# Moving the residual add of a triangle block to GpSimd, one normalisation pass to VectorE, and doubling the end buffers

## The diff under test

The tensors `x1` and `x2` between the stages now carry 4096 times their value (`XS = SA * SW`). The stage that makes `x1` leaves out its `DESCALE`; the group norms of `x1` and `x2` take an epsilon larger by `XS * XS`; the LSTM stage multiplies its residual by `1 / XS` in the instruction that adds it. With both addends at one scale, the residual add is a plain `tensor_tensor`. For the images before the last it moves from VectorE to GpSimd, where it alternates with the low halves; these run two tiles ahead of the adds. VectorE's statistics follow two tiles behind `outer` in place of one. In the first image the float32 normalisation `xn` is a `tensor_scalar` on VectorE and not an activation on ScalarE. The last image's output uses four slots in place of two for the residual (the two of `xin`, which are free by then, and the two of `xr`) and four for the result (two of `xo`, two in a part of `xh`), in an unrolled loop.

```diff
+XS = SA * SW
+DESCALE = 1.0 / XS
...
-            group_norm_coefficients(nc, n, stats1, coef, SA, first_loads)
+            group_norm_coefficients(nc, n, stats1, coef, SA, GN_EPS * XS * XS, first_loads)
...
+        ENDS = 4
+        spare = xh[:, 0:4 * PT * TILE].bitcast(F32)
+        end_xr = [xin[:, 0, :], xin[:, 1, :], xr[:, 0, :], xr[:, 1, :]]
+        end_xo = [xo[:, 0, :], xo[:, 1, :], spare[:, 0:PT * TILE], spare[:, PT * TILE:2 * PT * TILE]]
...
             @block.sync
...
+                for m in range(NL):
+                    sp.wait_ge(x2_done, (B - 1) * TILES + (m + 1) * PT)
+                    sp.dma_start(end_tiles(x2, m), halves_of(end_xo[m % ENDS])).then_inc(end_stored[m % ENDS], 16)
+                    if m + ENDS < NL:
+                        load_end(m + ENDS)
...
             @block.gpsimd
             def _(pool):
-                with pool.Fori(0, B * NB) as i:
+                def low(b, i, tt):
+
+                    T = b * TILES + (i * (2 * PT) + tt)
+                    pool.wait_ge(hi_done, T + 1)
+                    pool.wait_ge(xn_done, T + 1)
+                    nc.gpsimd.tensor_tensor(plane_tile(xl, i, tt), halves_of(xn[:, tt, :]),
+                                            plane_tile(xh, i, tt), ALU.subtract).then_inc(lo_done, 1)
+
+                def add(b, i, tt):
+
+                    k, u = divmod(tt, PT)
+                    if u == 0:
+                        pool.wait_ge(r_in[k], b * (16 * NB) + i * 16 + 16)
+                    pool.wait_ge(o_done, b * TILES + (i * (2 * PT) + tt + 1))
+                    nc.gpsimd.tensor_tensor(slot_tile(xo, k, u), slot_tile(xo, k, u), slot_tile(xr, k, u),
+                                            ALU.add).then_inc(x2_done, 1)
+
+                def rows(b, i, ahead):
+
                     for tt in range(2 * PT):
...
+                        if tt < PT:
+                            low(b, i, tt + PT)
+                        elif ahead:
+                            low(b, i + 1, tt - PT)
+                        add(b - 1, i, tt)
 
                 with pool.Fori(0, NB) as i:
                     for tt in range(2 * PT):
-                        gated(i, tt)
+                        low(0, i, tt)
+                with pool.Fori(1, B) as b:
+                    for tt in range(PT):
+                        low(b, 0, tt)
+                    with pool.Fori(0, NB - 1) as i:
+                        rows(b, i, True)
+                    rows(b, NB - 1, False)
...
             @block.scalar
             def _(act):
-                def hi(b, i, k, start=False):
+                def hi(b, i, k, start=False, own=False):
...
-                        nc.scalar.activation(halves_of(xn[:, k * PT + u, :]), slot_tile(xin, k, u), ACT.Identity,
-                                             bias=shift, scale=scale).then_inc(xn_done, 1)
+                        if not own:
+                            nc.scalar.activation(halves_of(xn[:, k * PT + u, :]), slot_tile(xin, k, u), ACT.Identity,
+                                                 bias=shift, scale=scale).then_inc(xn_done, 1)
...
-                def add(b, i, tt):
+                def stat(b, i, tt):
 
                     T = b * TILES + (i * (2 * PT) + tt)
-                    k, u = divmod(tt, PT)
-                    if u == 0:
-                        dve.wait_ge(r_in[k], b * (16 * NB) + i * 16 + 16)
-                    dve.wait_ge(o_done, T + 1)
-                    nc.vector.scalar_tensor_tensor(slot_tile(xo, k, u), slot_tile(xo, k, u), DESCALE, slot_tile(xr, k, u),
-                                                   ALU.mult, ALU.add).then_inc(x2_done, 1)
...
+                    k, u = divmod((tt - 2) % (2 * PT), PT)
+                    dve.wait_ge(x2_done, T - 1)
+                    nc.vector.bn_stats(st[:, bass.ds(T - 2, 1), :].rearrange("c a s -> c (a s)"),
                                        slot_tile(xo, k, u)).then_inc(st_done, 1)
 
                 def leave(b, i, tt, start):
+                    if not start:
+                        dve.wait_ge(st_done, b * TILES + (i * (2 * PT) + (tt - 3)))
                     outer(b, i, tt)
-                    if not (start and tt == 0):
+                    if not (start and tt < 2):
                         stat(b, i, tt)
-                    add(b, i, tt)
...
+                def first_norm(i, k, start):
+
+                    if not start:
+                        dve.wait_ge(lo_done, i * (2 * PT) + (k - 1) * PT)
+                    dve.wait_ge(x_in[k], i * 16 + 16)
+                    for u in range(PT):
+                        nc.vector.tensor_scalar(halves_of(xn[:, k * PT + u, :]), slot_tile(xin, k, u), coef[:, 0, 0:1],
+                                                coef[:, 0, 1:2], ALU.mult, ALU.add).then_inc(xn_done, 1)
...
+                        if first:
+                            first_norm(i, 0, start)
+                            first_norm(i, 1, start)
...
+                    nc.vector.tensor_tensor(end_tile(end_xo, m, u), end_tile(end_xo, m, u), end_tile(end_xr, m, u),
+                                            ALU.add).then_inc(x2_done, 1)
...
-                    nc.vector.tensor_tensor(xout[:, k, r, cols], hs[:, q, :], xres[:, k, r, cols],
-                                            ALU.add).then_inc(x3_rows, 1)
+                    nc.vector.scalar_tensor_tensor(xout[:, k, r, cols], xres[:, k, r, cols], 1.0 / XS, hs[:, q, :],
+                                                   ALU.mult, ALU.add).then_inc(x3_rows, 1)
```

More of the change, by code:

```diff
@@ L28 @@
 SW = 64.0
-DESCALE = 1.0 / (SA * SW)
+XS = SA * SW
+DESCALE = 1.0 / XS
 class Names:
@@ L67, in group_matrix, with group_norm_coefficients @@
                             pattern=[[GROUP, P // GROUP], [0, GROUP]], channel_multiplier=-1).then_inc(zeros_done, 1)
-def group_norm_coefficients(nc, n, stats, coef, gain, first_loads):
+def group_norm_coefficients(nc, n, stats, coef, gain, eps, first_loads):
     own = Names(nc, n.stage)
@@ L127, in _ @@
                                 pm[:, 0:B], pm[:, B:2 * B], mg, t,
-                                coef[:, :, 0], coef[:, :, 1], gain, GN_EPS)
+                                coef[:, :, 0], coef[:, :, 1], gain, eps)
 def rsqrt_and_shift(nc, link, to_root, from_root, mean_ps, second_ps, mg, t, scale_out, shift_out, gain, eps):
@@ L263, in leave @@
                                          acc[2 * k][:, :].rearrange("c (w m) -> c m w", w=4), ACT.Identity,
-                                         bias=bias[:, 0:1], scale=DESCALE).then_inc(out_done, 1)
+                                         bias=bias[:, 0:1]).then_inc(out_done, 1)
                     act.wait_ge(acc_done, 2 * t + 2)
@@ L268, in leave @@
                     nc.scalar.activation(into[:, :, 1:SK, 0:4], high[:, :, 0:SK - 1, :], ACT.Identity,
-                                         bias=bias[:, 0:1], scale=DESCALE)
+                                         bias=bias[:, 0:1])
                     nc.scalar.activation(into[:, :, 0, 0:4], high[:, :, SK - 1, :], ACT.Identity,
-                                         bias=bias[:, 0:1], scale=DESCALE).then_inc(out_done, 1)
+                                         bias=bias[:, 0:1]).then_inc(out_done, 1)
                     act.wait_ge(out_done, 2 * t + 2)
@@ L354, in _ @@
                 dve.wait_ge(summed, 1)
-                nc.vector.tensor_tensor(bias[:, :], acc[2 * DEPTH - 1][:, 0:1], bo[:, :], ALU.add).then_inc(bias_ready, 1)
+                nc.vector.tensor_scalar(bias[:, :], acc[2 * DEPTH - 1][:, 0:1], bo[:, 0:1], XS,
+                                        ALU.add, ALU.mult).then_inc(bias_ready, 1)
                 rest(1)
@@ L951, in stage_triangle, with end_tile @@
         PAIRS = B * NL
+        ENDS = 4
+        spare = xh[:, 0:4 * PT * TILE].bitcast(F32)
+        end_xr = [xin[:, 0, :], xin[:, 1, :], xr[:, 0, :], xr[:, 1, :]]
+        end_xo = [xo[:, 0, :], xo[:, 1, :], spare[:, 0:PT * TILE], spare[:, PT * TILE:2 * PT * TILE]]
+        end_in = [n.sem(f"end_in{k}") for k in range(ENDS)]
+        end_stored = [n.sem(f"end_stored{k}") for k in range(ENDS)]
+        def end_tile(slots, m, u):
+            return halves_of(slots[m % ENDS])[:, :, u * TILE // 2:(u + 1) * TILE // 2]
         with nc.Block() as block:
@@ L965, in load_r, with end_tiles, load_end @@
                     sp.dma_start(halves_of(xr[:, k, :]), dram_tiles(x1, i, k)).then_inc(r_in[k], 16)
+                def end_tiles(v, m):
+                    return dram_tiles(v, (B - 1) * NB + m // 2, m % 2)
+                def load_end(m):
+                    sp.dma_start(halves_of(end_xr[m % ENDS]), end_tiles(x1, m)).then_inc(end_in[m % ENDS], 16)
                 def store(i, k):
@@ L989, in _ @@
                     store(j, 0)
[L990 to L995, removed]
+                BEFORE = PAIRS // 2 - NB - 1
+                load_r(BEFORE, 0)
+                store(BEFORE - 1, 1)
+                load_r(BEFORE, 1)
```

(92 more changed lines are left out.)

## What the kernel has to compute

```python
a = jax.nn.sigmoid((x @ Wa1 + ba1) * (x @ Wa2 + ba2))
b = jax.nn.sigmoid((x @ Wb1 + bb1) * (x @ Wb2 + bb2))
...
g = jax.nn.sigmoid(x @ Wg + bg)
z = jnp.einsum('bikc,bkjc->bijc', a, b)
return g * (_ln(z, ln2_g, ln2_b) @ Wz + bz)
```

## Baseline

| what | value |
|---|---|
| time, median of 3 | 2774.8 us |
| profiled execution | 2765.01 us, span 2763.3 us |
| mean granted TensorE clock | 0.944 |
| triangle stage, first projection tiles to last output | about 795 to 1316 us of the span |
| first image projected | from 795 us; the first output tile (image 0, beside image 1) is at 899.3 us |
| a middle image, projection and triangle part | about 116 us |
| last image's output | 1247 to 1316 us |
| VectorE `outer` L1252, 128x512 | 743 ns mean, x96 |
| VectorE `stat` L1271, 128x512 | 681 ns mean, x124 |
| VectorE `multiply` L1285 / `ah` L1292 / `al` L1294, once per four tiles | 687 / 294 / 425 ns |
| ScalarE `xh` L1150 / gate L1163, 128x512 | 804 / 680 ns |
| ScalarE `half` L1170 / the two sigmoids L1176, L1179, once per four tiles | 581 / 409 / 406 ns |
| VectorE `add` L1263 waited for the DMA of `xr` | 33.7 us over the stage |
| GpSimd L1022 waited for the store of `xo` | 18.5 us |

### Profiler output for the unedited kernel

How to read it: one execution, slowest core, us unless ns; L and a number is a source line. 1 busy time by engine, 2 the same in 40 slices (tenths; PEclk the granted TensorE clock), 3 DMA queues, 4 the chain that set the end, 5 groups by cost and what they waited for, 6 DMA issues and landing times. The chain is left out here.

```text
span 2763.3 us, 49668 instructions
## 1 busy us (share of the span) xinstructions
PE 2393.1 (87%) x16276; PEld 1655.2 (60%) x16276; DVE 1906.2 (69%) x3652; ACT 1666.6 (60%) x3116; POOL 897.9 (32%) x956
## 2 busy tenths in 40 slices
PE   5999999678836767665699999999996999999999
PEld 1333333233314544443588888888885788888887
DVE  6666756566623878887477766677766777777777
ACT  3666666565657867763577777777775333333333
POOL 2222221000023424326333333333331444444444
PEclk9999999899968989886799999999998999999999
DMA  8788755899932757556433333333333233233231
GB/s 301 231 250 237 227 154 144 318 384 382 369 106 84 262 180 264 188 185 219 150 121 118 125 137 137 137 126 116 122 137 126 100 107 117 99 117 115 102 115 56
DMA packets 283657, 481.09 MB, mean 174 GB/s; under 512 B 15922, under 2 KB 149570, under 8 KB 269250
## 3 DMA queue, kind: packets, MB, share of 16 engines
q1 hardware_dynamic: 150066, 412.71, 42.2%
q10 hardware_dynamic: 133520, 67.51, 8.7%
HBM read 292.34 MB, written 168.95 MB: 167 GB/s over the span
## 5 line engine op out<-in xcount | busy, mean ns | idle before, releaser
L1505 PE MATMUL lstm_z<-lstm_hs,lstm_wr 128*128 128x256 f32 x2048 | 485.4, 380 | 0.0
L1505 PEld LDWEIGHTS lstm_z<-lstm_hs,lstm_wr 128*128 128x128 f32 x2048 | 370.0, 191 | 42.8
L1547 ACT ACTIVATE lstm_z<-lstm_z,lstm_bias 128x256 f32<-128x256 f32 x768 | 320.8, 443 | 24.8 <-PE lstm_z L1505 8.0
L1594 DVE TENSOR_TENSOR lstm_prod<-lstm_z,lstm_cell_gate 128x512 f32<-128x512 f32 x256 | 177.0, 692 | 219.2 <-ACT lstm_cell_gate L1547 219.2
L1660 POOL TENSOR_TENSOR lstm_xl<-lstm_xn,lstm_xh 128x512 f16<-128x512 f32 x128 | 176.6, 1381 | 450.1 <-ACT lstm_xh L1557 450.1
L1499 PE MATMUL lstm_z<-lstm_xh,lstm_wh 128*128 128x256 f16 x1024 | 279.7, 273 | 13.2 <-POOL lstm_xl L1660 13.2
L1499 PE MATMUL lstm_z<-lstm_xl,lstm_wh 128*128 128x256 f16 x1024 | 279.7, 273 | 0.0
L1499 PE MATMUL lstm_z<-lstm_xh,lstm_wl 128*128 128x256 f16 x1024 | 279.7, 273 | 0.0
L542 PE MATMUL dw_gate<-dw_xe,dw_vt 128*64 128x512 f32 x512 | 242.5, 596 | 23.7 <-DMA dw_xo<-dw_xe 20.0
L1010 POOL TENSOR_TENSOR tri_xl<-tri_xn,tri_xh 128x512 f32 x128 | 159.8, 1249 | 266.5 <-ACT tri_xn L1152 266.3
L542 PE MATMUL dw_gate<-dw_xo,dw_vt 128*64 128x512 f32 x512 | 242.5, 596 | 0.0
(11 more groups left out here) (282 smaller groups left out, 6549.0 us busy)
## 6 DMA issues: line engine op xcount, KB each, us to landing
dw_xq<-in_x_quads_dram SPq DMA_DIRECT2D x32, 1152.0 KB, 8.7
hf<-dw_bt ACTq DMA_DIRECT2D x64, 512.0 KB, 4.4
mix_hin<-hf SPq DMA_DIRECT2D x64, 512.0 KB, 5.6
mix_xin<-in_x_mix_dram SPq DMA_DIRECT2D x64, 512.0 KB, 6.7
tri_xin<-x SPq DMA_DIRECT2D x64, 512.0 KB, 3.5
tri_xr<-x SPq DMA_DIRECT2D x64, 512.0 KB, 4.3
x<-tri_xo SPq DMA_DIRECT2D x64, 512.0 KB, 3.1
lstm_xin<-x SPq DMA_DIRECT2D x32, 1024.0 KB, 8.8
```

The source lines that it names most:

```text
L1505: return nc.tensor.matmul(z[q][r % 2][:, g * N:(g + 1) * N], wr[:, GATE_W[g], :], hs[:, q, :], start=False, stop=True, skip_group_check=True)
L1547: return nc.scalar.activation(out, z[q][s][:, g * N:(g + 1) * N], fn, bias=bc[:, GATE_W[g]:GATE_W[g] + 1], scale=DESCALE)
L1594: nc.vector.tensor_tensor(prod[:, q, :, :].rearrange("c a n -> c (a n)"), z[q][s][:, 0:2 * N], cg[:, q, :, :].rearrange("c a n -> c (a n)" ...
```

## A guess before measuring

ScalarE was taken to bound the first image, VectorE then GpSimd the middle images, GpSimd's multiply with VectorE's add the last output. Savings of 18 + 10 + 6 = 34 us gave 2741 us; predicted 2742 us, range 2722 to 2765.

## Timing with the edit

Faster: a run takes 1.8% less time than it did.

The changed kernel takes 2727.1 us (median of 4 runs, 2725.9 to 2729.2), the kernel before 2775.4 us (4 runs, 2773.0 to 2782.7). The ratio is 0.982, 95% interval 0.980 to 0.984: 48 us less, where 34 us were forecast; the time lies inside the range of the prediction.

The account below looks back on a forecast made before the run.

Parts of the forecast that it names:

- First image: First image: ScalarE is the limit; taking 32 float32 normalisations off it saves 18 us.
- the 23 us of work: First image: 32 float32 normalisations leaving ScalarE, about 0.71 us of engine time each, some 23 us.
- Middle images: Middle images: the limit passes from VectorE to GpSimd; 0.3 to 0.6 us gained an iteration, 24 iterations, 10 us.
- The 10.8 us: Middle images before the change: VectorE's need per four tiles, 4 x (0.743 + 0.681 + 0.925) + 1.4, taken as the limit.
- 9.4 us for ScalarE: Middle images after the change: ScalarE's need per four tiles, about 9.4 us.
- 9.7 to 10.6 us for GpSimd: Middle images after the change: GpSimd's four low halves and four adds per four tiles, taken as the new limit.
- Last output: Last image's output, 2.16 us a tile before: four slots remove waits on transfers, 6 us saved.
- the 1.95 us: Last output: GpSimd multiply and VectorE add stretch each other, so about 1.26 + 0.69 us a tile stays.
- The chance of a slower kernel: Middle images: GpSimd's low half and add take 2.95 us a tile, the middle loses 26 us, 2787 us; chance 0.05.

## Looking back

### Why the prediction was right, and where its reasons were not

**First image, right in place and size.** The prediction said that ScalarE sets the pace of the first image, and that taking 32 float32 normalisations from it saves 18 us. The stretch, from the group norm ahead of the block to VectorE's first reduction of `z`, fell from 104.4 to 86.4 us, 18.0 us. With these activations alone put back, the stretch took 103.2 us, the kernel 2746.8 in place of 2727.1 us, and an iteration 9.26 in place of 7.02 us. The 5 us between the 23 us of work and the 18 us forecast were set down without a sum. The traces have them: ScalarE's busy time fell by 2.6 us an iteration (45.6 us in five against 32.5), 21 us in eight, and its waits grew by 0.37 us an iteration, 2.6 of 35.1 us now going to waits for TensorE's gate products. VectorE had the room: the same work takes it 0.93 us a tile in the mean, with what it waits for GpSimd in it, and it had been idle 39 of 46 us.

**Middle images, right outcome by luck, wrong limit.** The prediction said that VectorE sets the pace before, at 10.8 us an iteration, and that GpSimd would set it after the change, at 9.7 to 10.6 us, and give most back: 0.3 to 0.6 us gained an iteration, 10 us in all. The three images gained 13.9 us, and six iterations of each took 69.2, 68.9 and 68.8 us before and 64.6, 67.7 and 64.8 us after, 0.5 us an iteration in the mean. That this lies in the forecast is luck, since neither of the two sums was what set the pace. Two steps fail.

- The 10.8 us were a sum of instruction durations. It took the add at 0.925 us, a mean that holds the 32 adds of the last output at 1.18 us; in these images an add took 0.81 to 0.87 us. Neighbours overlap besides, and the iteration really took 11.5 us (69.2 us for six) with VectorE busy 9.5 of it. What held it was a ring: ScalarE's gate activation, which overwrites the gate of the image before, waited for VectorE's `outer`, which stood behind the adds; and the adds waited for the transfer of `xr`. The rows are, first of the kernel before, six iterations, ScalarE and then VectorE:

```profile
L1163 ACT ACTIVATE tri_gate<-tri_g,tri_bg 128x512 f32 x25 | 17.0, 680 | 13.9 <-DVE tri_xo L1252 13.9
...
L1263 DVE SCALAR_TENSOR_TENSOR tri_xo<-tri_xo,tri_xr 128x512 f32<-128x512 f32 x25 | 20.3, 812 | 8.6 <-DMA tri_xr<-x 8.5
```

  and of the changed kernel, six iterations of the same image, ScalarE:

```profile
L1224 ACT ACTIVATE tri_gate<-tri_g,tri_bg 128x512 f32 x25 | 17.0, 680 | 9.1 <-DVE tri_xo L1313 9.0
```

  ScalarE's busy time is the same (55.3 and 55.6 us); its wait for `outer` fell by 4.9 us, and the six iterations by 4.6 us (69.2 to 64.6). In the next image the wait fell by 1.3 us and the time by 1.2, in the last by 4.5 and 4.0. That is the gain of the middle. With the adds back on VectorE, all else as changed, the wait was 15.6 us in the first of the three images, the middle took 21.7 us more, 357.1 us, and the kernel 2756.0 us. So the gain hangs on where the add is done; the 7.8 us by which this middle exceeds that of the kernel before stay open.
- GpSimd did not become the limit, though it is the busiest engine there. With one add in four all but left out the middle took 335.5 us against 335.4. With one float32 normalisation in four all but left out on ScalarE, it took 326.3 us, while kernels with unaltered middle images have 332.8 to 338.3 us. ScalarE, busy 9.3 of 10.8 us, with its waits for `outer`, sets the pace. VectorE and TensorE (busy 7.4 and 8.5 us of 10.8), the other members of that ring, were not relieved, so what each is worth is not shown. The forecast counted 9.4 us for ScalarE and passed over it, because 9.7 to 10.6 us for GpSimd was the larger number; the waits that go with each were not counted.

**Last output, right mechanism, twice the size.** The prediction expected 6 us from four slots, since GpSimd's multiply and VectorE's add would still take 1.26 + 0.69 = 1.95 us a tile between them. The stretch, from the last reduction of `z` to the next group norm, gave 11.9 us; with two slots in place of four all of it was gone (93.9 us, against 94.1 before). The term that was mis-sized is the 1.95 us. VectorE in the changed kernel, tile after tile:

```profile
1236.64 1.15 DVE L1443 TENSOR_TENSOR tri_xh<-tri_xh,tri_xr 128x512 f32<-128x512 f32 x1
1237.71 0.68 DVE L1450 BATCH_NORM_STATS2 tri_st<-tri_xh 128x6 f32<-128x512 f32 x1
1238.31 1.15 DVE L1443 TENSOR_TENSOR tri_xo<-tri_xo,tri_xin 128x512 f32<-128x512 f32 x1
```

The adds start 1.67 us apart (1236.64 to 1238.31), not 1.95. The kernel before had this spacing too, at about one tile in four, and could have given the number. That the two instructions exclude each other was shown by giving the add one operand from PSUM: the multiply fell from 1.71 to 1.31 us, the add from 1.12 to 0.68, a tile to 1.23 us, and the kernel to 2713.3 us. So of the add's 0.69 us, 0.44 (1.67 less 1.23) are kept from the multiply; the rest passes beside it. The Trainium skill, SBUF — State Buffer, section "SBUF: two separate sides", says that a VectorE instruction with two SBUF inputs and a GpSimd instruction that reads SBUF contend for a shared port pair, and that whichever starts first has it as an exclusive lock for the whole instruction. The exclusion agrees with these traces, PSUM operand included. The whole instruction does not, if it means the duration in the profile: two of them would need 1.95 us a tile, or 1.83 by the starts of neighbours (1.23 us on GpSimd, 0.60 on VectorE), and the trace has 1.67.

**The chance of a slower kernel.** It rested on GpSimd taking 2.95 us for a low half and an add. They took 1.19 and 1.27 us in the mean, 2.46 us, and even that sum did not bind.

**The main cause.** The 48 us are three separate gains in the triangle block, 43.8 us of them seen in the traces: 18.0 us because ScalarE lost 32 activations in the first image (putting them back lengthened that stretch by 16.8 us, the kernel by 19.7), 13.9 us because the add no longer stood in front of VectorE's `outer` (putting it back lengthened the middle by 21.7 us, the kernel by 28.8), 11.9 us because four slots took the waits for released slots out of the last output (two slots lengthened it by 11.7 us, the kernel by 13.8). The remaining 4 us lie outside the block or in the spread of the kernel before, 2771.6 to 2785.9 us.

### What to carry to other kernels

Sum an engine's work by its busy time in a window, not by the mean durations of its instructions, and then add the waits that its own order forces on it: the busiest engine of a ring need not be the one that sets its pace. Before giving up a gain because an engine looks full, relieve it by a quarter and see whether anything moves. Where an add of VectorE with two SBUF operands runs beside GpSimd work, see whether one operand can lie in PSUM: here that freed both engines, 14.2 us over 32 tiles, in a kernel that left the residual out; what it costs to bring a residual there was not tried.

### What the runs showed of the hardware

- A VectorE addition with two SBUF operands and a GpSimd multiply side by side took 1.67 us a tile (about 0.69 and 1.26 us each undisturbed). With one operand of the addition in PSUM a tile took 1.23 us, and the last stretch was 14.2 us shorter for 32 tiles, 0.44 us a tile.
- VectorE's `tensor_scalar` over 128x512 float32 in SBUF took 534 ns at best and 930 ns in the mean beside GpSimd's low halves, 1386 ns at most. In a window of the first image GpSimd was busy 24.4 of 35.1 us, and this did not slow the image, since ScalarE was busy 32.5.
- The granted TensorE clock was 1.00 in the first image's steady part where the matmuls of five iterations took 35.1 us, and 0.85 where they took 46.3 us. In middle images of one kernel it lay between 0.86 and 0.95, and six iterations then took 71.4 and 67.0 us; which follows which is not shown.
